# Mixture of experts on one Trainium2 core: the expert loop written out, and the last tiles of one expert placed among the first products of the next

## The chip, the cores and the metric

The program runs on one core of a Trainium2 chip. A core has TensorE (PE; its weight loads are shown apart as PEld), VectorE (DVE), ScalarE (ACT), GpSimd (POOL) and SyncE (SP), which work through their own instruction streams and meet at semaphores. The metric is the device time of one execution in microseconds (us), taken as the median of several.

## What is computed

The reference is one block with gated cross-attention and a gated mixture of experts, for 16 sequences of 256 tokens with 512 features (4096 tokens). The change touches only the second half:

```python
# x: 4096 tokens x 512, after the attention residual; xt = layernorm(x)
scores = softmax(xt @ Wr)                    # 8 experts
G, idx = top_k(scores.T, k=1024)             # each expert picks 1024 tokens
h   = gelu(einsum("ekd,edh->ekh", xt[idx], W1) + b1)   # 512 -> 2048
X_e = einsum("ekh,ehd->ekd", h, W2) + b2               # 2048 -> 512
out[idx] += G * X_e
x = x + tanh(g_ffn) * out
```

## The kernel before

Attention and routing fill the first 944 us of the span. Then come the eight experts, one after another, which are the subject here. All matrix work is in float32 split into a high and a low part, so that one product is three matmuls (high*high, high*low, low*high) on 128x128 weights and 512 columns.

**Layer 1** of an expert has eight pairs `p` (two blocks of 128 hidden units each, for both halves of the tokens). A pair is made of seven products in the manner of Strassen, `product(e, p, 0)` to `product(e, p, 6)`, six matmuls each. They go to PSUM banks 0 to 2 (`ACC`). ScalarE copies the first (`keep_first`), VectorE makes five sums of them (`sum_of(n, 1)` to `(n, 5)`), ScalarE applies gelu to each. Product 4 waits for sum 1, product 5 for sum 2, products 1 and 2 of the next pair for sums 4 and 5.

**Weights of layer 1.** For every pair SyncE loads 512 KB (`load_pair`, `raw1`), VectorE makes four sums of them (`w1_sum`, tile `w_sums`), ScalarE makes the high parts (`w1_high`, part 0 and part 1, the second from `w_sums`), VectorE the low parts (`w1_low`, part 0 and part 1). The end of `w1_low(e, p, 1)` raises `w1_ready`, for which `product(e, p, 0)` waits.

**Layer 2** has 32 steps `s`, each with 256 KB of weights (`load_rows`, `w2_high`, `w2_low`) and one block of activations (`h_high`, `h_low`), both in rings of three buffers. One step is four tiles of 128 tokens, three matmuls each. Steps 0 to 15 (first 512 tokens, banks 4 to 7) run between the products of pairs 1 to 7; steps 16 to 31 (second 512 tokens, banks 0 to 3) run alone after pair 7. `layer2_end` joins steps 30 and 31, so that each of its four tiles has six matmuls. ScalarE reads a finished bank with `y_scale`, VectorE adds the bias with `y_add`, GpSimd scatters the rows to the output with an indirect DMA. Banks 0, 1 and 2 are the ones that products 0, 1 and 2 of the next expert open, so each of these waits for its `y_scale` (`y_scaled`).

**The tokens of the next expert** are prepared under layer 2: `find_tokens` (VectorE) and `place_tokens` (TensorE, 8 small matmuls each) under the pairs, `gather` (GpSimd), `turn_tokens` (transposes), `x_copy`, `x_high`, `x_sum`, `x_low` in the stretch without products.

Nothing reorders this: every engine executes the order in which the code is written out. The helper `experts` runs the body of an expert seven times in a hardware loop (`Fori`, branch at L1180) and writes out the eighth.

In the rows, L1714 is a matmul of a product, L1724 one of layer 2, L1774 one of `place_tokens`; on VectorE L1550 is `sum_of`, L1491 to L1498 `w1_sum`, L1511 `w1_low` part 1, L1479 `x_sum`, L1457 `x_low`, L1558 `y_add`, L1526 and L1518 `h_low` and `w2_low`; on ScalarE L1352 is `y_scale`, L1300 `w1_high` part 1, L1318 and L1307 `h_high` and `w2_high`, L1325 `keep_first`.

Of the kernel before, what the change touches and what calls it, by code (L numbers as in the profile page):

```python
# [14 lines left out]
P = 128  # L15
# [10 lines left out]
HB = DI // P  # L26
# [6 lines left out]
STILES = SLOTS // P  # L33
# [1058 lines left out]
PAIRS = HB // 2  # L1092
STEPS = 2 * HB
# [12 lines left out]
def expert_phase(nc, a, out, rows_dram, ident, tanh_g, raw1, raw2, w1_in, w2_in, index, b1, numbers, psum, sb_all,  # L1106
# [7 lines left out]
    with ctx:  # L1114
# [63 lines left out]
        def experts(eng, expert):  # L1178

            with eng.Fori(0, LAST_E) as e:  # L1180
                expert(e, False)
            expert(LAST_E, True)

        @block.sync
        def _(sp):
            def expert(e, last):
                for p in range(PAIRS):
                    if p + 2 < PAIRS or not last:
                        sp.wait_ge(w1_ready, PAIRS * e + p + 1)
                        sp.sem_inc(passed)  # L1190
                        load_pair(sp, a, raw1, w1_in, e + (p + 2) // PAIRS, (p + 2) % PAIRS)
                    for s in (2 * p, 2 * p + 1):
                        sp.wait_ge(w2_ready, STEPS * e + s + 1)
                        sp.sem_inc(passed)
                        load_rows(sp, a, raw2, w2_in, e, s + 2)
                    if p == 3:
                        sp.wait_ge(y_out, 8 * e + 8)
                        sp.sem_inc(passed)
                        sp.dma_start(b2[:], a["L0_ffn_b2"][e].partition_broadcast(P)).then_inc(b2_in, 16)
                for s in range(HB, STEPS):  # L1200
                    if s + 2 < STEPS or not last:
                        sp.wait_ge(w2_ready, STEPS * e + s + 1)
                        sp.sem_inc(passed)
                        load_rows(sp, a, raw2, w2_in, e + (s + 2) // STEPS, (s + 2) % STEPS)

            experts(sp, expert)

        @block.gpsimd
        def _(pool):
# [33 lines left out]
            def expert(e, last):  # L1243
                if not last:
# [15 lines left out]
        def _(act):  # L1260
# [106 lines left out]
            x_high(0, T4, 1, 0)  # L1367

            def expert(e, last):
                for p in range(PAIRS):  # L1370
                    n = PAIRS * e + p
                    keep_first(n)
                    if p + 1 < PAIRS:
                        w1_high(e, p + 1, 0)
                    w2_high(e, 2 * p)
                    if p + 1 < PAIRS:
                        w1_high(e, p + 1, 1)
                    gelu_first(e, p)
                    h_high(e, 2 * p)
                    gelu_sum(e, p, 3, h_second[:, 2 * p + 1], 2 * p + 1)  # L1380
                    gelu_sum(e, p, 4, h_first[1][:], 2 * p + 1)
                    h_high(e, 2 * p + 1)
                    w2_high(e, 2 * p + 1)
                    gelu_sum(e, p, 5, h_second[:, 2 * p], 2 * p)
# [32 lines left out]
                for t in range(STILES):  # L1417
                    y_scale(e, 1, t)
# [4 lines left out]
        def _(dve):  # L1423
# [177 lines left out]
            x_low(0, T4, 1, 0)  # L1601

            def expert(e, last):
                for p in range(PAIRS):
                    n = PAIRS * e + p
                    if p + 1 < PAIRS:
                        w1_sum(e, p + 1)
                    sum_of(n, 1, p)
                    if p + 1 < PAIRS:
                        w1_low(e, p + 1, 0)  # L1610
                    w2_low(e, 2 * p)
                    sum_of(n, 2, p)
                    sum_of(n, 3, p)
                    h_low(e, 2 * p)
                    if p + 1 < PAIRS:
                        w1_low(e, p + 1, 1)
                    sum_of(n, 4, p)
                    if p == 0:
                        gates_second(e)
                    if not last and p < 4:  # L1620
                        find_tokens(e, 2 * p)
                        find_tokens(e, 2 * p + 1)
                    if not last and p == 5:
                        found_tokens(e)
                    sum_of(n, 5, p)
                    h_low(e, 2 * p + 1)
                    w2_low(e, 2 * p + 1)
                for r in range(HB + 2):
# [36 lines left out]
                for t in range(STILES):  # L1665
                    y_add(e, 1, t)
# [4 lines left out]
        def _(pe):  # L1671
# [60 lines left out]
            def layer2_tiles(e, s, tiles, last=False):  # L1732
# [3 lines left out]
                for t in tiles:  # L1736
                    if s == 0 and t == 0:
                        pe.wait_ge(x_copied, 8 * e + 8)
                    if s == HB:
                        if t == 0:  # L1740
                            pe.wait_ge(h_done, 4 * PAIRS * (e + 1) - 3)
                        elif t < 3:
                            pe.wait_ge(sums, 5 * PAIRS * (e + 1) + t - 2 + 5)
                        elif not last:
                            pe.wait_ge(found_out, e + 1)
# [7 lines left out]
            def layer2_end(e):  # L1753

                layer2_wait(e, STEPS - 2)
                layer2_wait(e, STEPS - 1)
                for t in range(STILES):
# [24 lines left out]
            def expert(e, last):  # L1782
                for p in range(PAIRS):
                    before, after = 2 * p - 2, 2 * p - 1
                    product(e, p, 0)
                    product(e, p, 1)
                    product(e, p, 2)
                    if not last and 1 <= p <= 4:
                        place_tokens(e, 2 * p - 2)
                        place_tokens(e, 2 * p - 1)  # L1790
                    product(e, p, 3)
                    product(e, p, 4)
                    if p > 0:
                        layer2_tiles(e, before, (0, 1))
                    product(e, p, 5)
                    if p > 0:
                        layer2_tiles(e, before, (2, 3))
                    product(e, p, 6)
                    if p > 0:
                        layer2_tiles(e, after, (0, 1, 2, 3))  # L1800
                for r in range(HB):
                    layer2_tiles(e, HB - 2 + r, (0, 1, 2, 3), last)
# [6 lines left out]
                layer2_end(e)  # L1809
# [20 lines left out]
```

## Time and profile before

| | us |
|---|---|
| median of 3 runs | 2338.19 |
| lowest and highest | 2335.06, 2341.09 |
| the profiled execution | 2345.22 |
| its span in the trace | 2343.1 |
| busy: PE, PEld, DVE, ACT, POOL | 2195.1, 1894.1, 1416.2, 1245.8, 414.3 |

A row of the timeline gives start, duration, engine, line, operation and operands, and in brackets how long the engine had been idle before it and what ended that. The profile's ends of matmuls are modelled: matmuls overlap, so their pace is read from the difference of two starts.

### The profile page before, as it was taken

Reading aid. Unit: us, or ns where it says so; the run is one execution under the profiler, and the core shown is the slowest. Engines: PE = TensorE matmul, PEld = TensorE weight load, DVE = VectorE, ACT = ScalarE, POOL = GpSimd, SP = SyncE. Lnnn points to the kernel's source line nnn. Section 1 sums busy time; section 2 is a strip of 40 time slices with the busy share of each in tenths; the row PEclk is TensorE's granted clock in tenths of the full one; section 3 lists DMA queues with packets and bytes.
Section 4 is the critical chain, followed back from the end, with each engine's and each line's share of the span. In section 5 each row is a group of like instructions: output and inputs, shape, how many; then the busy total and the mean of one; then the engine's idle time right before and its main releaser. Section 6 shows DMA issues by size and latency. Waiting matters only on the chain.

```text
span 2343.1 us, 42611 instructions
## 1 busy us (share of the span) xinstructions
PE 2195.1 (94%) x12247; PEld 1894.1 (81%) x12247; DVE 1416.2 (60%) x3437; ACT 1245.8 (53%) x2349; POOL 414.3 (18%) x375
## 2 busy tenths in 40 slices
PE   6999999999999971899999999999999999999997
PEld 5999999999999960688788788788788788788886
DVE  3455545555545537765866866866767757757654
ACT  3566655565556620545555546546546546546543
POOL 2122322222232121002102102102102102102102
PEclk8899999999999965899999999999999999999999
DMA  4344434344333311134324424334334334334314
GB/s 155 90 118 132 122 99 117 110 124 122 111 110 113 99 66 46 52 96 114 87 94 118 96 85 120 92 95 113 92 95 114 87 95 122 78 95 122 95 47 97
DMA packets 147745, 236.28 MB, mean 101 GB/s; under 512 B 21312, under 2 KB 54224, under 8 KB 147536
## 3 DMA queue, kind: packets, MB, share of 16 engines
q1 hardware_dynamic: 132880, 199.50, 29.2%
q0 software_dynamic: 14656, 34.37, 7.7%
q8 instruction: 85, 1.39, 0.2%
q14 instruction: 124, 1.02, 0.1%
HBM read 149.77 MB, written 33.69 MB: 78 GB/s over the span
## 4 chain that ended last, share of the span: by engine, by line
PE 54%; DVE 3%; issue 2%; ACT 0%; DVEq 0%; POOL 0%; ACTq 0%; POOLq 0%
PE bank L1724 28%; PE bank L1714 24%; PE bank L1688 1%; DVE h_second L1550 1%; DVE y L1558 0%; DVE x_lo L1457 0%; PE bank L1774 0%; DVE h_lo L1526 0%; DVE h_first L1550 0%; DVE w_lo L1518 0%; POOL out_x L1233 0%; ACT y L1352 0%; ACT w_hi L1307 0%; DVE column L144 0%; DVE token L149 0%
## 5 line engine op out<-in xcount | busy, mean ns | idle before, releaser
L1724 PE MATMUL bank<-w_hi,h_hi 128*128 128x512 f32 x1024 | 401.9, 392 | 2.5 <-DVE w_lo L1518 2.4
L1724 PE MATMUL bank<-w_hi,h_lo 128*128 128x512 f32 x1024 | 399.0, 390 | 0.0
L1724 PE MATMUL bank<-w_lo,h_hi 128*128 128x512 f32 x1024 | 398.9, 390 | 0.0
L1714 PE MATMUL bank<-x_hi,w_hi 128*128 128x512 f32 x896 | 358.2, 400 | 25.5 <-DVE h_second L1550 15.3
L1714 PE MATMUL bank<-x_hi,w_lo 128*128 128x512 f32 x896 | 350.6, 391 | 0.0
L1714 PE MATMUL bank<-x_lo,w_hi 128*128 128x512 f32 x896 | 350.4, 391 | 0.0
L499 DVE CUSTOM_DVE_ANT_0 E<-bank,mask 128x128 f32<-128x128 f32 (+1 forms) x512 | 162.7, 355 | 241.0 <-PE bank L658 238.8
L473 ACT ACTIVATE ET<-bank 128x384 f32<-128x384 f32 x256 | 124.3, 486 | 217.9 <-PE bank L667 217.5
L1714 PEld LDWEIGHTS bank<-x_hi,w_hi 128*128 128x128 f32 x896 | 169.0, 189 | 75.4 <-DVE h_second L1550 28.1
L1724 PEld LDWEIGHTS bank<-w_hi,h_hi 128*128 128x128 f32 x1024 | 192.4, 188 | 43.9 <-DVE h_lo L1526 3.5
L1724 PEld LDWEIGHTS bank<-w_hi,h_lo 128*128 128x128 f32 x1024 | 192.3, 188 | 40.2
L1724 PEld LDWEIGHTS bank<-w_lo,h_hi 128*128 128x128 f32 x1024 | 192.4, 188 | 38.7
L1714 PEld LDWEIGHTS bank<-x_hi,w_lo 128*128 128x128 f32 x896 | 168.9, 189 | 36.3
L1714 PEld LDWEIGHTS bank<-x_lo,w_hi 128*128 128x128 f32 x896 | 169.3, 189 | 33.0
L1518 DVE TENSOR_TENSOR w_lo<-w_raw,w_hi 128x512 fp32r<-128x512 f32 x256 | 175.5, 686 | 17.1 <-ACT w_hi L1307 16.8
L1214 POOL COPY picks_in<-index 128x4 uint32 (+1 forms) x16 | 5.1, 321 | 935.9 <-DVE index L1583 565.5
L1307 ACT ACTIVATE w_hi<-w_raw 128x512 fp32r<-128x512 f32 x256 | 158.5, 619 | 19.1 <-DMA w_raw<-in_L_ffn_W 18.8
L1233 POOL DMA_INDIRECT out_x<-y,picks_out x64 | 120.2, 1879 | 257.5 <-DVE y L1558 235.7
L1341 ACT ACTIVATE h_second<-h_second,b 128x512 f32<-128x512 f32 x128 | 92.8, 725 | 126.3 <-DVE h_second L1550 126.0
L667 PE MATMUL bank<-ident,E 128*128 128x128 f32 x768 | 136.0, 288 | 15.9 <-ACT E L418 15.8
L1526 DVE TENSOR_TENSOR h_lo<-h_second,h_hi 128x512 fp32r<-128x512 f32 x128 | 88.4, 691 | 100.7 <-ACT h_hi L1318 99.0
L1318 ACT ACTIVATE h_hi<-h_second 128x512 fp32r<-128x512 f32 x128 | 80.9, 632 | 115.9 <-PE bank L1724 101.1
(232 smaller groups left out, 4787.7 us busy)
## 6 DMA issues: line engine op xcount, KB each, us to landing
w_raw<-in_L_ffn_W SPq DMA_DIRECT2D x256, 256.0 KB, 2.7
w_raw<-in_L_ffn_W SPq DMA_DIRECT2D x64, 512.0 KB, 4.1
K_stacked<-KT_hi SPq DMA_DIRECT2D x256, 64.0 KB, 2.2
Q_stacked<-QT_hi SPq DMA_DIRECT2D x256, 64.0 KB, 2.0
token_rows<-rows SPq DMA_DIRECT2D x16, 520.0 KB, 3.2
xin<-in_x SPq DMA_DIRECT2D x16, 512.0 KB, 3.6
cin<-in_ctx SPq DMA_DIRECT2D x16, 512.0 KB, 4.7
K_stacked<-KT_lo SPq DMA_DIRECT2D x128, 64.0 KB, 2.0
```

The source lines that it names most:

```text
L473: act.activation(ET[n % 2][:], PT[n % 2][:, 0:3 * P], ACT.Copy).then_inc(et_done, 1)
L499: ins = dve.tensor_tensor_reduce(out=E[e][:, lo:hi], in0=S[e][:, lo:hi], in1=mask[:, (1 - t) * P:2 * P], scale=-SCALE, scalar=-MASKED, op0 ...
L667: ins = pe.transpose(PT[n % 2][:, k * P:(k + 1) * P], E[n % 2][:, k * P:(k + 1) * P], ident[:])
L1233: pool.indirect_dma_start(out=out_rows, out_offset=bass.IndirectOffsetOnAxis(ap=picks_out[th][:, t:t + 1], axis=0), in_=y[:, t, :], in_off ...
L1307: act.activation(w2_hi[s % RING][:], raw2[s % 2][:], ACT.Copy).then_inc(w2_hi_done, 1)
L1318: act.activation(h_hi[s % RING][:], src[:] if s < HB else src, ACT.Copy).then_inc(h_hi_done, 1)
L1341: act.activation(tile, tile, ACT.Gelu, bias=b1[:, bass.ds(e, 1), m]).then_inc(h_done, 1)
L1518: dve.tensor_tensor(w2_lo[s % RING][:], raw2[s % 2][:], w2_hi[s % RING][:].bitcast(F32), ALU.subtract).then_inc(w2_ready, 1)
L1526: dve.tensor_tensor(h_lo[s % RING][:], src, h_hi[s % RING][:].bitcast(F32), ALU.subtract).then_inc(h_ready, 1)
L1550: dve.tensor_tensor(to, x, z, op).then_inc(sums, 1)
L1714: ins = pe.matmul(ACC[at][:, :], l[:, k, :], r[:, x, k, :], start=(at in OPEN and i == 0), stop=(i == 5), skip_group_check=True)
L1724: return pe.matmul((R, Q)[th][t][:, :], x[s % RING][:, cols], w[s % RING][:, :], start=(m == 0 and n == 0), stop=(m == HB - 1 and n == 2))
```

## The change

1. `experts` no longer loops: all eight experts are written out. The code of an expert is cut into `first_half` (the eight pairs) and `second_half` (layer 2 without products), and `expert(e, f)` is now the second half of `e` followed by the first half of `f = e + 1`.
2. TensorE: of `layer2_end`, tiles 0 and 1 stand before product 0 of the next expert, tile 2 behind product 0, tile 3 behind product 4. `place_tokens` goes from pairs 1 to 4 to pairs 2 to 5.
3. ScalarE: `w1_high` of the next expert's pair 1 is moved ahead of the four `y_scale`, which are spread over pair 0; `w2_high` of step 0 goes behind the last of them.
4. VectorE: `w1_sum` of the next expert's pair 1 is moved between the `x_low`; the four `y_add` go to pairs 1 to 3, `gates_second` from pair 0 to pair 4, `find_tokens` from pairs 0 to 3 to pairs 1 to 4, `found_tokens` from pair 5 to pair 6; in pair 0 `w2_low` of step 0 goes behind sum 3.
5. SyncE: the loads of the next expert's pairs 0 and 1 are issued ahead of layer-2 rows 18 and 19 instead of in pairs 6 and 7.

```diff
-            with eng.Fori(0, LAST_E) as e:
-                expert(e, False)
-            expert(LAST_E, True)
+            expert(None, 0)
+            for e in range(LAST_E):
+                expert(e, e + 1)
+            expert(LAST_E, None)
...
 (SyncE)
+                    for s in range(HB, STEPS):
+                        if f is not None and s < HB + 2:
+                            load_pair(sp, a, raw1, w1_in, f, s - HB)
...
 (ScalarE, first_half(e, f))
+                    if p == 0 and e is not None:
+                        y_scale(e, 1, 0)
+                        y_scale(e, 1, 1)
                     keep_first(n)
+                    if p == 0 and e is not None:
+                        y_scale(e, 1, 2)
...
+                    gelu_first(f, p)
+                    if p == 0:
+                        if e is not None:
+                            y_scale(e, 1, 3)
+                        w2_high(f, 0)
+                    h_high(f, 2 * p)
...
 (ScalarE, second_half, r == 16)
                         x_high(e + 1, T4, 1, 0)
+                        w1_high(e + 1, 1, 0)
+                        w1_high(e + 1, 1, 1)
...
 (VectorE, first_half)
                     sum_of(n, 3, p)
+                    if p == 0:
+                        w2_low(f, 0)
+                    h_low(f, 2 * p)
                     if p + 1 < PAIRS:
+                        w1_low(f, p + 1, 1)
                     sum_of(n, 4, p)
...
+                    if e is not None and 0 < p < 4:
+                        if p == 1:
+                            y_add(e, 1, 0)
+                        y_add(e, 1, p)
...
 (VectorE, second_half)
                         x_low(e + 1, T2, 1, 1)
+                        w1_sum(e + 1, 1)
...
 (TensorE, first_half)
+                    if p == 0 and e is not None:
+                        layer2_end(e, (0, 1))
+                    product(f, p, 0)
+                    if p == 0 and e is not None:
+                        layer2_end(e, (2,))
+                    product(f, p, 1)
+                    product(f, p, 2)
...
+                    product(f, p, 3)
+                    product(f, p, 4)
+                    if p == 0 and e is not None:
+                        layer2_end(e, (3,))
```

ScalarE where one expert ends and the next begins, before (bank0 to bank3 are the finished layer-2 tiles, w1_hi1 the high parts of pair 1):

```order
L1283 ACTIVATE x_hi<-xs 128x1024
L1346 REGISTER_ALU
L1349 REGISTER_ALU
L1352 ACTIVATE y<-bank0,gate1 128x512
L1346 REGISTER_ALU
L1352 ACTIVATE y<-bank1,gate1 128x512
L1346 REGISTER_ALU
L1352 ACTIVATE y<-bank2,gate1 128x512
L1348 REGISTER_ALU
L1352 ACTIVATE y<-bank3,gate1 128x512
L1180 REGISTER_ALU
L1180 COMPARE_AND_BRANCH
```

The same place after:

```order
L1294 ACTIVATE x_hi<-xs 128x1024 x3
L1305 ACTIVATE w1_hi1<-w1_raw1 128x512
L1307 ACTIVATE w1_hi1<-w1_raw1 128x256
L1311 ACTIVATE w1_hi1<-w_sums 128x1024
L1363 ACTIVATE y<-bank0,gate1 128x512
L1363 ACTIVATE y<-bank1,gate1 128x512
L1336 ACTIVATE first_product<-bank0 128x512
L1363 ACTIVATE y<-bank2,gate1 128x512
L1345 ACTIVATE h_first0<-bank0,b1 128x512
L1363 ACTIVATE y<-bank3,gate1 128x512
L1318 ACTIVATE w2_hi0<-w2_raw0 128x512
L1329 ACTIVATE h_hi0<-h_first0 128x512
```

The three `w1_hi1` rows now stand ahead of the first `y`, and the `y` of bank 3 ahead of `w2_hi0` and `h_hi0`.

VectorE at the end of an expert after the change (before, the four `x_lo` stood together, then the four `y`, and `w_sums` behind the branch):

```order
L1554 TENSOR_TENSOR w2_lo1<-w2_raw1,w2_hi1 128x512
L1515 TENSOR_TENSOR xs<-xs 128x2x512
L1493 TENSOR_TENSOR x_lo<-xs,x_hi 128x1024 x2
L1527 TENSOR_TENSOR w_sums<-w1_raw1 128x256
L1528 TENSOR_TENSOR w_sums<-w1_raw1 128x256
L1531 TENSOR_TENSOR w_sums<-w_sums,w1_raw1 128x256
L1534 TENSOR_TENSOR w_sums<-w_sums,w1_raw1 128x256
L1493 TENSOR_TENSOR x_lo<-xs,x_hi 128x1024 x2
```

`w_sums` of pair 1 now ends behind two of the four `x_lo`, and no `y` row stands there.

VectorE in pair 0 before, from sum 1 to sum 4:

```order
L1550 TENSOR_TENSOR h_second<-first_product,bank1 128x512
L1507 TENSOR_TENSOR w1_lo1<-w1_raw1,w1_hi1 128x512
L1509 TENSOR_TENSOR w1_lo1<-w1_raw1,w1_hi1 128x256
L1518 TENSOR_TENSOR w2_lo0<-w2_raw0,w2_hi0 128x512
L1550 TENSOR_TENSOR h_second<-bank1,first_product 128x512
L1550 TENSOR_TENSOR h_second<-h_second,bank2 128x512
L1526 TENSOR_TENSOR h_lo0<-h_first0,h_hi0 128x512
L1511 TENSOR_TENSOR w1_lo1<-w_sums,w1_hi1 128x1024
L1550 TENSOR_TENSOR h_first1<-bank1,first_product 128x512
```

And after:

```order
L1586 TENSOR_TENSOR h_second<-first_product,bank1 128x512
L1543 TENSOR_TENSOR w1_lo1<-w1_raw1,w1_hi1 128x512
L1545 TENSOR_TENSOR w1_lo1<-w1_raw1,w1_hi1 128x256
L1586 TENSOR_TENSOR h_second<-bank1,first_product 128x512
L1586 TENSOR_TENSOR h_second<-h_second,bank2 128x512
L1554 TENSOR_TENSOR w2_lo0<-w2_raw0,w2_hi0 128x512
L1562 TENSOR_TENSOR h_lo0<-h_first0,h_hi0 128x512
L1547 TENSOR_TENSOR w1_lo1<-w_sums,w1_hi1 128x1024
L1586 TENSOR_TENSOR h_first1<-bank1,first_product 128x512
```

`w2_lo0` went from ahead of sum 2 to behind sum 3; `w1_lo1` from `w_sums` still stands behind it and `h_lo0`.

## Rows read from the trace of the kernel before

**Rows 1.** The page: busy time of each engine, share of the span, instructions.

```profile
PE 2195.1 (94%) x12247; PEld 1894.1 (81%) x12247; DVE 1416.2 (60%) x3437; ACT 1245.8 (53%) x2349; POOL 414.3 (18%) x375
```

**Rows 2.** The chain of work that ended last: start, us, what.

```profile
1070.32 16.32 PE bank L1724 x72
```

**Rows 3.** Timeline of TensorE, end of the second expert, first pair of the third.

```profile
1293.67 0.47 PE L1724 MATMUL bank<-w_hi,h_hi 128*128 128x512 f32 x1 [0.19 <-DVE w_lo L1518]
...
1299.78 0.49 PE L1714 MATMUL bank<-x_hi,w_hi 128*128 128x512 f32 x1 [0.41 <-issue]
...
1306.12 0.50 PE L1714 MATMUL bank<-x_hi,w_hi 128*128 128x512 f32 x1 [0.61 <-DVE h_second L1550]
...
1308.67 0.51 PE L1714 MATMUL bank<-x_hi,w_hi 128*128 128x512 f32 x1 [0.90 <-DVE h_second L1550]
...
1315.21 0.50 PE L1714 MATMUL bank<-x_hi,w_hi 128*128 128x512 f32 x1 [0.77 <-DVE h_second L1550]
...
1316.70 0.36 PE L1774 MATMUL bank<-token,slot 128*128 128x16 bf16 x8
...
1320.08 0.39 PE L1724 MATMUL bank<-w_hi,h_hi 128*128 128x512 f32 x1
```

**Rows 4.** The same for the sixth and seventh expert (loop), then the seventh and eighth.

```profile
1986.58 0.47 PE L1724 MATMUL bank<-w_hi,h_hi 128*128 128x512 f32 x1 [0.52 <-DVE w_lo L1518]
...
2012.84 0.39 PE L1724 MATMUL bank<-w_hi,h_hi 128*128 128x512 f32 x1
...
2159.42 0.47 PE L1724 MATMUL bank<-w_hi,h_hi 128*128 128x512 f32 x1
...
2182.75 0.39 PE L1724 MATMUL bank<-w_hi,h_hi 128*128 128x512 f32 x1
```

**Rows 5.** Timeline of VectorE around the same border as rows 3.

```profile
1293.44 1.22 DVE L1479 TENSOR_TENSOR xs<-xs 128x1024 f32<-128x1024 f32 x1
1294.57 4.62 DVE L1457 TENSOR_TENSOR x_lo<-xs,x_hi 128x1024 fp32r<-128x1024 f32 x4
...
1303.80 0.42 DVE L1491 TENSOR_TENSOR w_sums<-w_raw 128x256 f32<-128x256 f32 x1 [1.95 <-issue]
...
1309.36 0.69 DVE L1526 TENSOR_TENSOR h_lo<-h_first,h_hi 128x512 fp32r<-128x512 f32 x1
1309.96 1.22 DVE L1511 TENSOR_TENSOR w_lo<-w_sums,w_hi 128x1024 fp32r<-128x1024 f32 x1
```

**Rows 6.** Timeline of ScalarE around the same border.

```profile
1286.10 0.63 ACT L1307 ACTIVATE w_hi<-w_raw 128x512 fp32r<-128x512 f32 x1
...
1299.52 0.69 ACT L1352 ACTIVATE y<-bank,gate 128x512 f32<-128x512 f32 x1 [0.67 <-PE bank L1724]
...
1305.58 1.06 ACT L1300 ACTIVATE w_hi<-w_sums 128x1024 fp32r<-128x1024 f32 x1 [0.74 <-DVE w_sums L1498]
1306.55 0.67 ACT L1334 ACTIVATE h_first<-bank,b 128x512 f32<-128x512 f32 x1
```

**Rows 7.** Busy time by stretches in the attention part; the last columns are clock, DMA share, GB/s.

```profile
303.00:306.00 3.00, 0.96 (x9) 0.96 (x9) 1.14 (x5) 1.72 (x5) 0.28 (x1) 1.00 0.46 113
306.00:309.00 3.00, 2.94 (x17) 2.83 (x17) 2.31 (x9) 2.00 (x5) 0.00 (x0) 0.61 0.44 108
309.00:312.00 3.00, 3.00 (x24) 3.00 (x24) 0.98 (x5) 2.32 (x6) 0.00 (x0) 0.82 0.24 59
```

**Rows 8.** Timeline of TensorE in that stretch, and in the first expert.

```profile
305.04 0.55 PE L667 MATMUL bank<-ident,E 128*128 128x128 f32 x3 [2.09 <-ACT E L418]
...
952.98 0.79 PE L1714 MATMUL bank<-x_hi,w_hi 128*128 128x512 f32 x1 [6.80 <-DVE x_lo L1457]
...
958.26 0.57 PE L1714 MATMUL bank<-x_hi,w_hi 128*128 128x512 f32 x1
```

**Rows 9.** DMA issues of the page: count, KB each, us to landing.

```profile
w_raw<-in_L_ffn_W SPq DMA_DIRECT2D x256, 256.0 KB, 2.7
w_raw<-in_L_ffn_W SPq DMA_DIRECT2D x64, 512.0 KB, 4.1
```

More of the change, by code:

```diff
@@ L1196, in expert @@
[L1196 to L1204, printed above, removed]
+                        sp.dma_start(b2[:], a["L0_ffn_b2"][f].partition_broadcast(P)).then_inc(b2_in, 16)
@@ new lines, in expert @@
+            def expert(e, f):
+                if e is not None:
+                    for s in range(HB, STEPS):
+                        if f is not None and s < HB + 2:
+                            load_pair(sp, a, raw1, w1_in, f, s - HB)
+                        if s + 2 < STEPS or f is not None:
+                            sp.wait_ge(w2_ready, STEPS * e + s + 1)
+                            sp.sem_inc(passed)
+                            load_rows(sp, a, raw2, w2_in, e + (s + 2) // STEPS, (s + 2) % STEPS)
+                if f is not None:
+                    first_half(f)
@@ L1241, in _, with expert @@
             gather(0, 1)
-            def expert(e, last):
-                if not last:
+            def expert(e, f):
+                if e is None:
+                    return
+                if f is not None:
                     pool.wait_ge(index_set, e + 1)
@@ L1416, in expert @@
                         x_high(e + 1, T4, 1, 0)
-                for t in range(STILES):
-                    y_scale(e, 1, t)
+                        w1_high(e + 1, 1, 0)
+                        w1_high(e + 1, 1, 1)
+                if last:
+                    for t in range(STILES):
+                        y_scale(e, 1, t)
+            def expert(e, f):
+                if e is not None:
+                    second_half(e, f is None)
+                if f is not None:
+                    first_half(e, f)
             experts(act, expert)
@@ L1664, in expert @@
                         x_low(e + 1, T4, 1, 0)
-                for t in range(STILES):
-                    y_add(e, 1, t)
+                if last:
+                    for t in range(STILES):
+                        y_add(e, 1, t)
+            def expert(e, f):
+                if e is not None:
+                    second_half(e, f is None)
+                if f is not None:
+                    first_half(e, f)
             experts(dve, expert)
@@ L1730, in layer2_wait, with layer2_tiles @@
                 pe.wait_ge(w2_ready, STEPS * e + s + 1)
-            def layer2_tiles(e, s, tiles, last=False):
+            def layer2_tiles(e, s, tiles):
                 if 0 in tiles:
@@ L1743, in layer2_tiles @@
                             pe.wait_ge(sums, 5 * PAIRS * (e + 1) + t - 2 + 5)
-                        elif not last:
+                        elif e < LAST_E:
                             pe.wait_ge(found_out, e + 1)
@@ L1751, in layer2_tiles, with layer2_end @@
                     ins.then_inc(step_done, 1)
[L1753 to L1757, printed above, removed]
+            def layer2_end(e, tiles):
+                if 0 in tiles:
+                    layer2_wait(e, STEPS - 2)
+                    layer2_wait(e, STEPS - 1)
+                for t in tiles:
                     for n in range(3):
@@ L1808, in expert @@
                         turn_tokens(e + 1, 1, 2 * (r - 10) + 1)
-                layer2_end(e)
+                if last:
+                    layer2_end(e, (0, 1, 2, 3))
+            def expert(e, f):
+                if e is not None:
+                    second_half(e, f is None)
+                if f is not None:
+                    first_half(e, f)
             experts(pe, expert)
```

109 lines of the change are left out of this document (56 added, 53 removed).

## The prediction

> **What bounds the kernel now.** I first read the page: TensorE is busy for 2195.1 of 2343.1 us, VectorE for 1416.2 [rows 1]. The reader is to see that only idle TensorE can be won. The chain of waits then gives its pace: 72 matmuls of 512 columns start within 16.32 us, 0.227 us each [rows 2]. That is the floor of every stretch without a wait.
>
> Third, the timeline of TensorE where one expert ends and the next begins. From the first matmul of the joined last steps to the first layer-2 matmul in pair 1 there are 96 large matmuls (24 of layer 2, 42 of pair 0, 30 of pair 1), so 21.8 us at that pace. The loop's second border takes 1320.08 - 1293.67 = 26.4 us [rows 3], its sixth 26.3, the last one, behind the loop and so in straight code, 23.3 [rows 4]. So a border of the loop loses 4.5 us and the last 1.5. Rows 3 name the parts: 0.41 us "issue" ahead of product 0 (the branch), 0.61 ahead of product 4 (sum 1 is late, because `w1_sum` started only at 1303.80, behind 1.95 us of "issue" on VectorE [rows 5]), 0.90 ahead of product 5 (it must wait for a sum of product 4), 0.77 ahead of product 2 of pair 1 (sum 5 is late behind `find_tokens`); each restart costs 0.1 to 0.2 more. About 0.3 is the work of `place_tokens`, which the change only puts elsewhere [rows 3]. What can be won is thus six times 4.2 and once 1.5, 27 us. The transposes and the rest of an expert show no such wait.
>
> **What the change removes.** The branch goes (0.41, and 1.95 on VectorE). Tile 3 between products 4 and 5 is six matmuls, 1.36 us, more than the 0.90 it is to cover. `find_tokens` and `y_add` leave pair 0, so sum 5 is in time. All of the 27 us would go if nothing new were late.
>
> **What comes in its place, first wait.** Product 0 opens bank 0 and must wait until ScalarE's `y_scale` has read tile 0 out of it. Before, all four tiles lay between; now only tile 1 does. That would do, if ScalarE were free: `y_scale` needs 0.69 us [rows 6]. But the order of ScalarE has `w1_high` part 1 of pair 1 ahead of it, and that waits for `w1_sum`, which on VectorE now stands behind `x_sum`, two `x_low`. I carry the rows of the second border over, since nothing before it changes. VectorE starts `x_sum` at 1293.44, the first `x_low` at 1294.57, and one `x_low` takes (4.62 - 1.22) / 3 = 1.13, so `w1_sum` starts at 1296.8 [rows 5]. From the start of `w1_sum` to the start of `w1_high` part 1 it was 1305.58 - 1303.80 = 1.78, and ScalarE's next instruction came 0.97 later [rows 5, 6]: `y_scale` starts at 1299.6, ends at 1300.3, and with the 0.1 that a semaphore takes product 0 starts at 1300.4. TensorE is through with tiles 0 and 1 at 1293.67 + 12 x 0.227 + 0.1 for the restart = 1296.5. **It stands idle for 3.9 us**, and 0.1 goes on the restart: 4.0.
>
> **Second wait.** Product 0 of pair 1 waits for `w1_low` part 1 of pair 1. On VectorE that stands behind `w2_low` and `h_low` of step 0, whose high parts ScalarE makes only after the `y_scale` of tile 3. Counted from the end of tile 3 on TensorE: `y_scale` starts at +0.3 (24 matmuls from 1293.67 end at 1299.2, `y_scale` starts at 1299.52 [rows 3, 6]); ScalarE's instructions follow one another 0.09 before the end of the last one, so `w2_high` (0.63) starts at +0.9 and ends at +1.54; VectorE then takes `w2_low` at about +1.66, `h_low` at +2.26 (0.60 apart [rows 5]), `w1_low` at +2.86, which takes 1.22, and TensorE can go on at +4.2. It had only products 5 and 6 in between, 2.7 us. **Idle 1.45**, with the restart 1.55. Before, `w1_low` started at 1309.96, long before its use.
>
> **Third wait.** Sums 4 and 5 of pair 0 shift by as much. Behind them VectorE waits for ScalarE's high part of step 1, and then has `h_low`, `w2_low`, `w1_sum` (1.66) and sum 1 of pair 1. I make that +10.1 against product 4 of pair 1 at +9.7: 0.4 with the restart. The bounds are 0 and 1.
>
> **Sum at full clock.** A border then takes 21.8 + 0.1 + 4.0 + 1.55 + 0.4 = 27.8, and 0.3 for `place_tokens` elsewhere: 28.1 against 26.35, six times 1.75 = 10.5; the last 27.8 against 23.3, 4.5. Together **15 us more**. The first expert has no tiles to place: it loses its waits of pair 0 and gets 0.3 to 0.4 at two of the places above; I take 0.
>
> **The clock.** An idle stretch of 2.09 us of TensorE at 305.04 [rows 8], with 0.96 us of work in three, was followed by stretches at granted clocks of 0.61 and 0.82 [rows 7], so (0.39 + 0.18) x 3 = 1.7 us of full clock lost, before it was back at 2.4 GHz. After the idle 6.8 us ahead of 952.98, twelve matmuls took 5.28 us instead of 2.72, a loss of 2.6 [rows 8]. A wait of 3.9 us lies between, so I expect the fall to 1.2 GHz at all seven borders: 7 x 1.7 = **12 us**, bounds 0 and 7 x 2.6 = 18. The waits of 0.9 us never did it. The stretch at half speed lies in product 0, tile 2 and product 1, where TensorE is the bound.
>
> The Trainium skill (TensorE: Matmul & The Clock Gate, "What's actually happening") says that half rate is the state into which the engine falls after an idle stretch, and that activity lifts it. Read strictly, as a stretch without any activity at all, it would spare most borders here, since the phase would have to fit; the sum would be some 10 us lower. Rows 7 and 8 show the fall after a pause with work in the same stretch.
>
> **Edits that I cost at nothing.** `y_add` (0.7 us each), `find_tokens` and `place_tokens` move into pairs that have layer-2 tiles between their products: sum 5 there has 12 matmuls and two products, 5.4 us, before anyone needs it, and pair 1, the fullest, adds some 4 us on VectorE. Cover gone, it would be 1 us per border. The scatters follow the `y_add` and no product waits for them; `gather` starts a pair later, with 15 us and more to spare. SyncE's two pair loads now run ahead of rows 18 and 19: a load of 512 KB lands 1.4 us later than one of 256 KB [rows 9], so the bounds are 0 and 1.4 per border; I take 0, since conversion runs two steps ahead of TensorE, and keep 7 x 1.4 = 10 for the range.
>
> **Sum.** 15 + 12 = 27 us. The profiled execution took 2345.2 us (span 2343.1), 7 more than the median of 2338.2; it would become 2372, the median **2365**.
>
> **The rivals.** (a) *The waits come, the clock does not fall*: 2338 + 15 = 2353. For it speaks that dense matmuls stand on both sides of the wait, unlike at 305 us; against it the 2.09 that sufficed there. (b) *Faster*: `y_scale` of tile 0 is not held up, since `w1_sum` is done before TensorE has finished tile 1. Then the first wait and the fall are gone, 7 x 1.95 of the other two remain, and 27 - 14 = 13 are won: 2325. It decides at a first wait of 2 us: below, seven borders lose less than the 27 us of before. For it speaks that my times are carried over from an order with a branch; against it that VectorE has no idle time from 1293.44 to the second `x_low`, and that 1.9 us is more than any single duration there. (c) *Late weights on top*: rows 18 and 19 hold up layer 2 by up to 1.4 us per expert: 2375. (d) *No difference*: the first wait comes out near 2 us and without a fall: 2338.
>
> **How the numbers follow.** Forecast 0.66, (a) 0.14, (c) 0.07, (b) 0.08, (d) 0.05. The range leaves out (b) and (d): down to (a) with the first wait one us shorter, 2353 - 7 = 2346; up to the forecast with the higher clock loss, 2371, and part of (c): 2377. A difference of under 0.3%, 7 us, counts as none, about what a measurement of this kernel can tell. Faster 0.08, same 0.06, slower 0.86.
>
> **What would show it.** In the timeline after: TensorE idle 3 to 4 us ahead of the product behind tiles 0 and 1, released by ScalarE's `y`, and there ScalarE waiting for `w_sums`; 1 to 2 us ahead of product 0 of pair 1, released by `w_lo`; matmuls 0.43 us apart behind the first; no idle "issue" at borders, none ahead of product 5 or of product 2 of pair 1. From the first tile to pair 1's first layer-2 matmul 29 to 30 us instead of 26.4. The prediction is wrong if `y_scale` of tile 0 starts right behind its tile, or if all of this stands there and the granted clock stays at 1.00.

## The result and the profile after

| | before | after |
|---|---|---|
| median, us | 2339.5 (4 runs) | 2372.2 (4 runs) |
| lowest and highest | 2335.06, 2341.09 | 2364.81, 2375.78 |
| the profiled execution, us | 2345.22 | 2369.76 |
| its span | 2343.1 | 2368.0 |
| from product 1 of the first expert to the end | 1390.1 | 1420.0 |
| of that, the seven borders together | 181.4 | 209.9 |

The ratio is 1.0148, with a 95% interval of 1.0123 to 1.0174: the changed kernel is 1.5% slower. Forecast were 2365 us, a range of 2346 to 2377, and "slower" with 0.86.

The line before the last is the measure that the rest of this text goes by. Attention and routing are the same code in every kernel here, and yet product 1 of the first expert starts at 952.98 us in the trace of before [rows 8] and between 941.76 and 950.39 in all others. That scatter hides what a few us in the experts do; a stretch that begins at that product leaves it out. I call it the expert part. It grew by 29.9 us. It comes from one trace of each kernel, and its differences from the kernel before are up to 7 us away from those of the medians (e1). The last line counts only the borders, each from the first matmul of the joined steps to the first layer-2 matmul of pair 1; it grew by 28.5 us. Where the clock holds, borders written in the same way agree within 0.2 us in one trace, so this is the finest measure here.

The page of the kernel after:

```profile
PE 2203.0 (93%) x12247; PEld 1902.0 (80%) x12247; DVE 1414.5 (60%) x3437; ACT 1242.8 (52%) x2349; POOL 408.4 (17%) x375
```

Busy times are those of before [rows 1]; TensorE's has grown by 8 us with the same 12247 matmuls, the first sign that some ran slower. What it waited for from 1000 us on (total, times, longest):

```profile
PE bank L1770 <- ACT y L1363: 26.2, 7, 3.8
PE bank L1770 <- DVE w_lo L1547: 8.8, 7, 1.3
PE bank L1780 <- DVE w_lo L1554: 3.2, 4, 1.4
```

Two rows with seven times each, one per border: 3.7 us for `y_scale` (now L1363) and 1.26 us for `w1_low` part 1 (L1547). Before, no border has the second, and one of seven has an idle time ahead of product 0 that the profile puts down to `y_scale` (1.28 us at 1820.21). (L1770 is now a product, L1780 layer 2.)

The timeline of TensorE at the second border, the one of rows 3:

```profile
1292.81 0.47 PE L1780 MATMUL bank<-w_hi,h_hi 128*128 128x512 f32 x1
...
1295.42 0.39 PE L1780 MATMUL bank<-w_hi,h_lo 128*128 128x512 f32 x1
1299.54 0.77 PE L1770 MATMUL bank<-x_hi,w_hi 128*128 128x512 f32 x1 [3.73 <-ACT y L1363]
1300.11 0.63 PE L1770 MATMUL bank<-x_lo,w_hi 128*128 128x512 f32 x1
...
1301.81 0.63 PE L1770 MATMUL bank<-x_hi,w_lo 128*128 128x512 f32 x1
1302.24 0.46 PE L1780 MATMUL bank<-w_hi,h_hi 128*128 128x512 f32 x1
...
1312.99 0.39 PE L1770 MATMUL bank<-x_hi,w_lo 128*128 128x512 f32 x1
1314.64 0.50 PE L1770 MATMUL bank<-x_hi,w_hi 128*128 128x512 f32 x1 [1.26 <-DVE w_lo L1547]
...
1321.97 0.39 PE L1780 MATMUL bank<-w_hi,h_hi 128*128 128x512 f32 x1
```

The last of the 12 matmuls of tiles 0 and 1 starts at 1295.42, then TensorE is idle for 3.73 us. Product 0 runs with 0.43 us between starts, half the pace. There is no idle time ahead of product 5 and none ahead of product 2 of pair 1, where rows 3 had 0.90 and 0.77, and no "issue" at the border. From the first matmul of the joined steps to the first layer-2 matmul of pair 1 it is 29.2 us, against 26.4 [rows 3]; at the last border:

```profile
2177.94 0.47 PE L1780 MATMUL bank<-w_hi,h_hi 128*128 128x512 f32 x1 [0.53 <-DVE w_lo L1554]
2184.68 0.76 PE L1770 MATMUL bank<-x_hi,w_hi 128*128 128x512 f32 x1 [3.77 <-ACT y L1363]
2200.87 0.50 PE L1770 MATMUL bank<-x_hi,w_hi 128*128 128x512 f32 x1 [1.26 <-DVE w_lo L1547]
2208.20 0.39 PE L1780 MATMUL bank<-w_hi,h_hi 128*128 128x512 f32 x1
```

30.3 us against 23.3 [rows 4].

Why `y_scale` is late is told by VectorE and ScalarE at the same border. VectorE:

```profile
1292.58 1.22 DVE L1515 TENSOR_TENSOR xs<-xs 128x1024 f32<-128x1024 f32 x1
1293.71 2.35 DVE L1493 TENSOR_TENSOR x_lo<-xs,x_hi 128x1024 fp32r<-128x1024 f32 x2
1295.98 0.42 DVE L1527 TENSOR_TENSOR w_sums<-w_raw 128x256 f32<-128x256 f32 x1
...
1297.22 0.43 DVE L1534 TENSOR_TENSOR w_sums<-w_sums,w_raw 128x256 f32<-128x256 f32 x1
```

ScalarE:

```profile
1294.87 0.62 ACT L1305 ACTIVATE w_hi<-w_raw 128x512 fp32r<-128x512 f32 x1
1295.39 0.40 ACT L1307 ACTIVATE w_hi<-w_raw 128x256 fp32r<-128x256 f32 x1
1297.77 1.06 ACT L1311 ACTIVATE w_hi<-w_sums 128x1024 fp32r<-128x1024 f32 x1 [1.97 <-DVE w_sums L1534]
1298.73 1.25 ACT L1363 ACTIVATE y<-bank,gate 128x512 f32<-128x512 f32 x2
...
1310.80 0.69 ACT L1363 ACTIVATE y<-bank,gate 128x512 f32<-128x512 f32 x1 [2.05 <-PE bank L1780]
1311.39 0.62 ACT L1318 ACTIVATE w_hi<-w_raw 128x512 fp32r<-128x512 f32 x1
1311.91 0.62 ACT L1329 ACTIVATE h_hi<-h_first 128x512 fp32r<-128x512 f32 x1
```

ScalarE itself stands idle for 1.97 us, waiting for `w_sums`, with a finished tile 0 behind it in its queue. The two `y` of tiles 0 and 1 come only at 1298.73. The last three rows are the chain behind tile 3 which holds up `w1_low`.

The clock, by stretches of 3 us (the last columns are granted clock, DMA share, GB/s):

```profile
1295.00:1298.00 3.00, 0.81 (x4) 0.34 (x2) 2.85 (x6) 1.03 (x3) 0.00 (x0) 1.00 0.53 178
1298.00:1301.00 3.00, 1.46 (x4) 1.20 (x5) 1.92 (x2) 1.98 (x3) 0.00 (x0) 0.66 0.00 0
1301.00:1304.00 3.00, 3.00 (x12) 2.40 (x11) 0.00 (x0) 0.60 (x2) 0.00 (x0) 0.77 0.00 0
```

Counting the starts 0.43 us apart behind the first wait gives 13, 5, 7, 12, 11, 7 and 10 at the seven borders, 65 in all. Each loses 0.2 us: 13.0 us. (e4 will show 15.0 for the whole of the slow stretches.)

### The profile page after: what moved, and what is told of

It is laid out like the page before. It is cut to its first block, busy times and chain, and to the rows that moved or that the text cites. A ratio compares the mean times of both kernels' runs of the same rounds, so it can differ in the third digit from the quotient of the medians.

```text
span 2368.0 us, 38695 instructions
## 1 busy us (share of the span) xinstructions
PE 2203.0 (93%) x12247; PEld 1902.0 (80%) x12247; DVE 1414.5 (60%) x3437; ACT 1242.8 (52%) x2349; POOL 408.4 (17%) x375
## 4 chain that ended last, share of the span: by engine, by line
PE 52%; DVE 4%; issue 3%; ACT 1%; DMA 0%; POOL 0%; DVEq 0%; ACTq 0%; SPq 0%; POOLq 0%
PE bank L1780 27%; PE bank L1770 24%; PE bank L1744 1%; DVE w_lo L1554 1%; DVE x_lo L1493 1%; DVE h_lo L1562 0%; DMA w_raw<-in_L_ffn_W 0%; DVE xs L1515 0%; ACT h_hi L1329 0%; DVE w_sums L1531 0%; DVE h_second L1586 0%; ACT y L1363 0%; ACT h_first L1352 0%; ACT w_hi L1318 0%; PE bank L1831 0%
## 5 line engine op out<-in xcount | busy, mean ns | idle before, releaser
L1780 PE MATMUL bank<-w_hi,h_hi 128*128 128x512 f32 x1024 | 404.5, 395 | 3.6 <-DVE w_lo L1554 3.2
L1780 PE MATMUL bank<-w_lo,h_hi 128*128 128x512 f32 x1024 | 401.4, 392 | 0.0
L1780 PE MATMUL bank<-w_hi,h_lo 128*128 128x512 f32 x1024 | 401.3, 392 | 0.0
L1770 PE MATMUL bank<-x_hi,w_hi 128*128 128x512 f32 x896 | 359.6, 401 | 43.3 <-ACT y L1363 26.2
L1770 PE MATMUL bank<-x_lo,w_hi 128*128 128x512 f32 x896 | 353.4, 394 | 0.0
L1770 PE MATMUL bank<-x_hi,w_lo 128*128 128x512 f32 x896 | 353.2, 394 | 0.0
L1770 PEld LDWEIGHTS bank<-x_hi,w_hi 128*128 128x128 f32 x896 | 171.0, 191 | 88.8 <-issue 31.1
L1780 PEld LDWEIGHTS bank<-w_hi,h_hi 128*128 128x128 f32 x1024 | 194.1, 190 | 45.7 <-DVE h_lo L1562 4.8
L1780 PEld LDWEIGHTS bank<-w_hi,h_lo 128*128 128x128 f32 x1024 | 193.9, 189 | 41.0
L1780 PEld LDWEIGHTS bank<-w_lo,h_hi 128*128 128x128 f32 x1024 | 194.1, 190 | 39.6
L1242 POOL DMA_INDIRECT out_x<-y,picks_out x64 | 114.4, 1787 | 590.7 <-DVE y L1594 559.3
L1770 PEld LDWEIGHTS bank<-x_hi,w_lo 128*128 128x128 f32 x896 | 170.8, 191 | 37.2
L1770 PEld LDWEIGHTS bank<-x_lo,w_hi 128*128 128x128 f32 x896 | 171.0, 191 | 34.2
L417 ACT ACTIVATE E<-E,least 128x128 f32<-128x128 f32 x256 | 102.1, 399 | 58.8 <-DVE least L499 54.7
```

The costliest lines, as they stand in the source:

```text
L417: act.activation(E[e][:, 0:P], E[e][:, 0:P], ACT.Exp, bias=least[e][:, 0:1], scale=-1.0)
L1242: pool.indirect_dma_start(out=out_rows, out_offset=bass.IndirectOffsetOnAxis(ap=picks_out[th][:, t:t + 1], axis=0), in_=y[:, t, :], in_off ...
L1770: ins = pe.matmul(ACC[at][:, :], l[:, k, :], r[:, x, k, :], start=(at in OPEN and i == 0), stop=(i == 5), skip_group_check=True)
L1780: return pe.matmul((R, Q)[th][t][:, :], x[s % RING][:, cols], w[s % RING][:, :], start=(m == 0 and n == 0), stop=(m == HB - 1 and n == 2))
```

## The experiments

Theory: the loss is made of three things that can be taken away one by one. A wait for `y_scale`, which stands behind a high part that waits for `w_sums` (7 x 4.0 = 28 us); the fall of the clock that this wait brings (13); and a wait for `w1_low`, which stands behind the chain of tile 3 (7 x 1.5 = 10.6). Together 52 us, which eat the 27 us won and 25 more; the expert part shows 30. The rivals: one tile is too little work to cover `y_scale` in any order; VectorE is the bound in pair 0; the slow matmuls have another cause; the written-out code costs something of its own; the moved loads do.

### e1: high parts behind the first y_scale

```diff
 (ScalarE, first_half, p == 0)
                         y_scale(e, 1, 0)
+                        w1_high(f, 1, 0)
                         y_scale(e, 1, 1)
+                        w1_high(f, 1, 1)
                     keep_first(n)
 (second_half, r == 16)
-                        w1_high(e + 1, 1, 0)
-                        w1_high(e + 1, 1, 1)
```

> One edit to the changed kernel: on ScalarE the high parts of the next expert's pair 1 go behind the first y_scale (part 0) and behind the second (part 1), instead of ahead of all four. Theory: product 0 is late only because y_scale of tile 0 stands behind the high part that waits for w_sums. Then the idle 3.7 us ahead of product 0 goes at all seven borders (7 x 4.0 = 28 us), and with it the fall of the clock (13.0 us by the count of matmuls 0.43 us apart in the changed kernel): 2372 - 41 = 2331. The 1.3 us ahead of product 0 of pair 1 stay. Rival: tile 0 must be read anyway and one tile is too little to cover it, whatever stands ahead: idle of 1 us or more stays there, and the time above 2350.

Measured: 2328.3 us, ratio to the kernel before 0.998 (0.9962 to 0.9997). The expert part is 1378.1, 41.9 us less than after (40.2 of them at the borders), where 41 were expected. Against the kernel before it is 12.0 us less, while the medians differ by only 5; that gap is not explained. ScalarE at the second border:

```profile
1284.78 0.67 ACT L1363 ACTIVATE y<-bank,gate 128x512 f32<-128x512 f32 x1
1285.35 0.62 ACT L1305 ACTIVATE w_hi<-w_raw 128x512 fp32r<-128x512 f32 x1
...
1287.67 1.07 ACT L1311 ACTIVATE w_hi<-w_sums 128x1024 fp32r<-128x1024 f32 x1 [0.82 <-DVE w_sums L1534]
```

and TensorE there:

```profile
1285.33 0.39 PE L1780 MATMUL bank<-w_hi,h_lo 128*128 128x512 f32 x1
1285.59 0.47 PE L1770 MATMUL bank<-x_hi,w_hi 128*128 128x512 f32 x1
...
1299.64 0.50 PE L1770 MATMUL bank<-x_hi,w_hi 128*128 128x512 f32 x1 [1.26 <-DVE w_lo L1547]
```

Product 0 follows tile 1 at once. One tile covers `y_scale`, as long as nothing stands ahead of it. The second wait stays at 1.26 us, seven times, and no slow stretch is left at a border.

### e2: low part of the sums first

```diff
 (VectorE, first_half, behind sum 3)
                     if p == 0:
+                        w1_low(f, 1, 1)
                         w2_low(f, 0)
                     h_low(f, 2 * p)
-                    if p + 1 < PAIRS:
+                    if 0 < p < PAIRS - 1:
                         w1_low(f, p + 1, 1)
```

> One edit to the changed kernel: on VectorE in pair 0 the low part of the next pair's w_sums (w1_low part 1) goes ahead of w2_low and h_low of step 0. Theory: the idle 1.26 us ahead of product 0 of pair 1 goes (1.42 us between starts, with the slow restart 1.5): 7 x 1.5 = 10.6 less, 2361.5; the first wait and the clock stay as they are. Rival: VectorE is the bound in pair 0, so the wait only moves to sums 4 and 5 (products 1 and 2 of pair 1): no change.

Measured: 2356.7 us, ratio 1.0098 (1.0072 to 1.0124). The expert part is 1410.2, 9.8 us less than after. TensorE in that stretch:

```profile
1294.95 0.48 PE L1771 MATMUL bank<-x_hi,w_hi 128*128 128x512 f32 x1 [3.73 <-ACT y L1363]
...
1315.01 0.50 PE L1771 MATMUL bank<-x_hi,w_hi 128*128 128x512 f32 x1 [0.35 <-DVE h_second L1586]
```

The wait for `w1_low` is gone, the first is untouched. A small one has grown, 0.35 us ahead of product 4 of pair 1: the third wait of the prediction, which had been 0.05 idle and 0.2 between starts.

### e3: both

> Edits e1 and e2 together. Theory: the two waits are independent, so 2372 - 41 - 10.6 = 2320, 0.8% below the kernel before, no idle of TensorE over 0.3 us in the first pairs. Rival: once the first wait is gone the second grows, since tile 3 comes earlier against the chain behind it: 2325 to 2335.

Measured: 2314.9 us, ratio 0.9932 (0.9909 to 0.9954). Expert part 1370.2, 49.8 less than after: 41.9 and 9.8 add up to 51.7 (at the borders 40.2 and 8.4, together 48.1), so the two waits are nearly independent. The changed kernel with two orders mended is faster than the one before. By its ratio it is no faster than the kernel before with nothing but its loop written out (e5, 0.993).

### e4: the wait filled with matmuls

```diff
 (TensorE, first_half, p == 0)
                         layer2_end(e, (0, 1))
+                        pe.wait_ge(x_copied, 8 * f + 8)
+                        for _ in range(16):
+                            pe.matmul(R[0][:, :], h_hi[(STEPS - 1) % RING][:, 0:P], w2_hi[(STEPS - 1) % RING][:, :],
+                                      start=True, stop=True)
```

> The changed kernel with 16 more matmuls of 512 columns between tile 1 and product 0, into bank 4, which nothing reads before it is opened anew: TensorE works 3.6 of the 3.9 us in which it would stand idle. The result is the same. Theory: what the idle time costs beyond itself is the clock, which falls because TensorE stood still: no matmuls 0.43 us apart behind product 0, granted clock 1.00 at the borders, 2372 - 13 = 2359. Rival: the slow stretch has another cause (the products at the border read operands that other engines write at the time): it stays, 2372 or more.

Measured: 2352.9 us, ratio 1.0087 (1.0061 to 1.0114). Expert part 1405.5, 14.5 less than after with 112 matmuls more; the borders alone are 15.0 less (194.9). TensorE at the first border:

```profile
1114.14 3.79 PE L1847 MATMUL bank<-w_hi,h_hi 128*128 128x512 f32 x16
1118.08 0.47 PE L1770 MATMUL bank<-x_hi,w_hi 128*128 128x512 f32 x1 [0.15 <-ACT y L1363]
1118.39 0.40 PE L1770 MATMUL bank<-x_lo,w_hi 128*128 128x512 f32 x1
```

and its clock there, where the kernel after has 0.58 and 0.50 (1121 to 1127, around its product 0 at 1122.14):

```profile
1115.00:1118.00 3.00, 2.93 (x13) 2.08 (x12) 2.85 (x5) 1.70 (x3) 0.00 (x0) 1.00 0.03 10
1118.00:1121.00 3.00, 2.92 (x13) 2.46 (x14) 0.45 (x1) 1.11 (x2) 0.00 (x0) 1.00 0.00 0
```

Product 0 starts at its fixed moment as before, only now at full pace, with the same operands and neighbours. So the slow stretch comes from standing still. It costs 15.0 us over the seven borders, 2 more than the count of 13.0, which leaves out the starts at the ends of each slow stretch (after the wait at 1299.54 the first two matmuls of the kernel after are 0.57 us apart, here 0.31).

### e5: only the loop written out

```diff
 (the kernel before)
-            with eng.Fori(0, LAST_E) as e:
+            for e in range(LAST_E):
                 expert(e, False)
```

> The kernel before with one edit: the loop over seven experts is written out, no work is moved. Theory: at the six borders of the loop the 0.4 to 1.3 us ahead of product 0 and the late first sum (0.4 to 0.6 ahead of product 4) go, as at the last border, which had neither: 6 x 1.2 = 7 us less, 0.3%. The waits ahead of product 5 (0.90) and of product 2 of pair 1 (0.77) stay. Rival: straight code has to be fetched too, and what the branch cost comes back as other idle 'issue' time: no change.

Measured: 2325.0 us, ratio 0.993 (0.9905 to 0.9955). Expert part 1379.2, 10.9 us less than before. At the six borders inside the loop it is 8.1 less, 1.35 each (25.0 instead of 26.3 us), where 7 were expected; the last border, straight code in both, is the same. The other 2.8 lie outside the borders, where the traces of the other kernels differ by 2.5 among themselves, and are not explained. VectorE at the second border has no "issue" time any more (compare 1303.80 in rows 5):

```profile
1288.86 2.74 DVE L1558 SCALAR_TENSOR_TENSOR y<-b,gate,y 128x512 f32<-128x512 f32 x4
1291.51 0.42 DVE L1491 TENSOR_TENSOR w_sums<-w_raw 128x256 f32<-128x256 f32 x1
```

and of the four waits in rows 3 two are left:

```profile
1296.91 0.47 PE L1714 MATMUL bank<-x_hi,w_hi 128*128 128x512 f32 x1 [0.99 <-DVE h_second L1550]
...
1303.53 0.50 PE L1714 MATMUL bank<-x_hi,w_hi 128*128 128x512 f32 x1 [0.91 <-DVE h_second L1550]
```

Straight code costs nothing that shows. This part of the change alone is a gain of 0.7%, so the moves cost 1420.0 - 1379.2 = 41 us.

### e6: tiles together again

```diff
 (TensorE, first_half, p == 0)
-                        layer2_end(e, (0, 1))
+                        layer2_end(e, (0, 1, 2, 3))
                     product(f, p, 0)
-                    if p == 0 and e is not None:
-                        layer2_end(e, (2,))
...
-                    if p == 0 and e is not None:
-                        layer2_end(e, (3,))
```

> The changed kernel with one part undone: on TensorE all four tiles of the last two steps stand ahead of product 0 again; the orders of ScalarE and VectorE stay as changed. Theory: the first wait is a fixed moment (w_sums, high part, y_scale), so 2.7 us more work in front leaves 1.0 to 1.2 of the 3.7 us, and at that length the clock does not fall (13 us); tile 3 is early, so the wait of 1.26 ahead of pair 1 shrinks to 0.3; the 0.9 us ahead of product 5 come back. Per border 4 to 5 us less: ratio to the kernel before 1.00 (0.995 to 1.005). Rival: interleaving the tiles is what costs: then all waits but the 0.9 go, ratio 0.99.

Measured: 2336.1 us, ratio 0.998 (0.9964 to 0.9996). Expert part 1387.7, 32.3 less than after; the borders are 30.9 less, 4.4 each. TensorE:

```profile
1288.37 0.47 PE L1770 MATMUL bank<-x_hi,w_hi 128*128 128x512 f32 x1 [1.05 <-ACT y L1363]
...
1296.81 0.47 PE L1770 MATMUL bank<-x_hi,w_hi 128*128 128x512 f32 x1 [0.99 <-DVE h_second L1586]
```

With 2.7 us more work in front, the first wait shrinks from 3.73 to 1.05, and the clock stays. The wait ahead of pair 1 shrinks to 0.25 between starts (1299.41 to 1299.89, idle 0.09), close to the 0.3 expected; the 0.99 ahead of product 5 is back. The rival, that interleaving itself costs, fails: the wait for `y_scale` is there with all four tiles in front, only shorter.

### e7: sums earlier

```diff
 (VectorE, second_half, r == 15)
                         x_sum(e + 1, T4)
+                        w1_sum(e + 1, 1)
                         x_low(e + 1, T1, 0, 0)
 (r == 16)
                         x_low(e + 1, T2, 1, 1)
-                        w1_sum(e + 1, 1)
```

> The changed kernel with w_sums of the next expert's pair 1 two x_low (2.27 us) earlier on VectorE. Theory: the idle time ahead of product 0 falls by just that, from 3.73 to 1.5 us, at seven borders (16 us), and an idle stretch of 1.5 us is too short for the clock to fall, as the 1.26 us one is (13 us): 29 less, 1.2% (ratio 1.0025 to the kernel before). Rival: the clock falls with 1.5 us as well: 16 less, ratio 1.008. Rival: another instruction sets the wait: it does not move.

Measured: 2338.3 us, ratio 0.9991 (0.9972 to 1.001). Expert part 1389.4, 30.6 less than after, where 29 were expected.

```profile
1294.52 0.47 PE L1770 MATMUL bank<-x_hi,w_hi 128*128 128x512 f32 x1 [1.66 <-ACT y L1363]
...
1308.26 0.50 PE L1770 MATMUL bank<-x_hi,w_hi 128*128 128x512 f32 x1 [1.26 <-DVE w_lo L1547]
```

The wait falls from 3.73 to 1.66, by 2.07 for a shift of 2.27, and the clock stays. The borders are 29.7 us less: 14.5 are idle time, and the other 15.2 agree with the 15.0 that e4 gives for the clock.

### e8: sums in the gap

```diff
 (VectorE, first_half, on top of e3)
                     sum_of(n, 5, p)
+                    if p == 0:
+                        dve.wait_ge(w1_ready, PAIRS * f + 2)
+                        dve.sem_inc(passed)
+                        w1_sum(f, 2)
                     h_low(f, 2 * p + 1)
 (w1_sum(f, p + 1) ahead of sum 1 now from pair 2 on)
```

> e3 with w_sums of pair 2 put ahead of h_low of step 1 in pair 0, into the 1.17 us in which VectorE waits there for ScalarE. Theory: the last idle time at a border, 0.33 us ahead of product 4 of pair 1, goes: 8 x 0.4 = 3 us less than e3, ratio to the kernel before 0.992. Rival: h_low of step 1 is then late by 0.5 us and something behind it waits: no change against e3 (0.9932).

Measured: 2311.7 us, ratio 0.9883 (0.9854 to 0.9912). Expert part 1365.5, 4.7 less than e3 (3 were expected). From 1000 us on TensorE has one kind of wait left:

```profile
PE bank L1785 <- DVE w_lo L1554: 2.0, 4, 0.8
```

This is the fastest version found, 1.2% faster than the kernel before and 2.6% faster than the one after.

### e9: the same with the tiles together

e6's edit on top of e8.

> e8 with one part undone: all four tiles of the last two steps stand ahead of product 0 again, so that only the written-out loop and the new orders of ScalarE and VectorE are left. It shows what placing tiles between the products brings by itself, once it causes no wait. Theory: it brings the 0.99 us ahead of product 5 and its restart, 1.15 per border, nothing else: expert part (from product 1 of the first expert to the end) 8 us longer than in e8, 1373.5 against 1365.5. Rival: tiles between products also cover the sums of pair 0; without them more waits appear: 15 us or more longer.

Measured: 2320.3 us, ratio 0.9934 (0.9911 to 0.9957). Expert part 1376.3, 10.8 more than e8. Each border has the 0.99 us ahead of product 5 again, and the seven together are 8.3 longer (165.7 against 157.4); the rest lies mostly in the irregular waits ahead of the joined steps (`w_lo`), which vary by a few us from trace to trace. So placing tiles between products is worth about 8 us, once nothing waits on it, and the idea of the change was right.

### e10: the loads back

```diff
 (SyncE, on top of e8)
-                        if f is not None and s < HB + 2:
-                            load_pair(sp, a, raw1, w1_in, f, s - HB)
...
-                    if p + 2 < PAIRS:
-                        load_pair(sp, a, raw1, w1_in, f, p + 2)
+                    if p + 2 < PAIRS or f < LAST_E:
+                        load_pair(sp, a, raw1, w1_in, f + (p + 2) // PAIRS, (p + 2) % PAIRS)
```

> e8 with SyncE's part of the change undone: the loads of the next expert's pairs 0 and 1 are issued in pairs 6 and 7 again. The prediction took their move at nothing, with a bound of 1.4 us per expert. Theory: nothing changes in the expert part (1365.5, within 1 us), and the waits of 0.2 to 1.0 us ahead of the joined steps (w_lo) stay as irregular as they are in the kernel before. Rival: those waits come from the moved loads: they go at most borders, 2 to 3 us less.

Measured: 2312.0 us, ratio 0.9892 (0.9861 to 0.9924), the same as e8. Expert part 1367.8. The waits ahead of the joined steps did not go:

```profile
PE bank L1783 <- DVE w_lo L1552: 4.5, 6, 1.3
```

2.5 us more than in e8, about what the expert part is longer by; the borders are the same, 157.4. The moved loads cost nothing that shows, and those waits have another cause, which stays open.

### e11: the wait filled in part

e4 with 5 matmuls instead of 16.

> e4 with 5 instead of 16 additional matmuls ahead of product 0: TensorE stands still for 3.73 - 5 x 0.227 = 2.6 us at each border. The result is the same. Known so far: 3.73 us idle was followed by half clock at all seven borders, 1.65 and 1.26 us at none. Theory: 2.6 is long enough at most borders, since 2.09 us sufficed once in the attention part, where the work around was less dense: slow stretches at 4 or more of seven, expert part 1413 to 1420. Rival: between dense matmuls it takes over 3 us: none, 1407.

Measured: 2356.6 us, ratio 1.0092 (1.0057 to 1.0126). From product 1 to the end 1410.0. With 2.6 us idle the clock fell at three borders of seven. At the second it did not:

```profile
1294.63 0.47 PE L1770 MATMUL bank<-x_hi,w_hi 128*128 128x512 f32 x1 [2.64 <-ACT y L1363]
...
1295.17 0.40 PE L1770 MATMUL bank<-x_hi,w_lo 128*128 128x512 f32 x1
```

and at the third it did, in the middle of product 0:

```profile
1469.44 0.47 PE L1770 MATMUL bank<-x_hi,w_hi 128*128 128x512 f32 x1 [2.60 <-ACT y L1363]
...
1470.22 0.51 PE L1770 MATMUL bank<-x_hi,w_hi 128*128 128x512 f32 x1
1470.53 0.63 PE L1770 MATMUL bank<-x_lo,w_hi 128*128 128x512 f32 x1
```

Neither side was right: four or more were expected, or none. The length of the pause alone does not decide at 2.6 us.

## Why the prediction was right, and where it missed

- **What could be won, 27 us.** The waits of rows 3 are gone after the change, but that alone does not give their sum. e8, in which nothing new waits, has borders 24.0 us shorter than before (157.4 against 181.4), 3 less than forecast: each takes 22.5 us and not the 21.8 of the floor. Written out alone, the loop gave 8.1 of it (e5). That the rest of an expert shows no such wait was read too kindly: ahead of the joined steps the trace of before has 0.2 to 0.6 us at six borders (0.19 in rows 3), and they stay.
- **First wait.** Forecast 3.9 us between starts, measured 3.89 (idle 3.73) at the second border, 3.88 to 3.93 at all seven. e1 and e7 show that the cause is the one named: the place of `w1_high` part 1 ahead of `y_scale`, and the moment of `w_sums`.
- **Second wait.** Forecast 1.45 idle, measured 1.26 (1.42 between starts), by the named cause (e2).
- **Third wait.** Forecast 0.4 with the restart, bounds 0 and 1; measured 0.2 between starts, 0.3 with the restart. It becomes 0.35 idle when the second wait goes (e2, e3).
- **Clock.** Forecast a fall at seven borders and 12 us. It fell at seven, and e4, which shows the cause, puts the price at 15.0: right in kind, 3 us too small, since the 1.7 us per border came from another place [rows 7] and it is 2.1 here. Rival (a), the same waits at full clock, is refuted for 3.7 us; for waits of up to 1.66 us the clock does hold (e6, e7).
- **Edits costed at nothing.** The loads: shown (e10), and with them rival (c), late weights, falls. `y_add`, `find_tokens` and `place_tokens` in later pairs: no wait of TensorE stands in pairs 1 to 7 in the trace after, but for the second and the third wait.
- **The sum.** 27 us were forecast and the expert part shows 29.9. At full clock the borders were to grow by 13.2 (six times 27.8 against 26.35, once against 23.3); e4 against the kernel before gives 13.5. The clock adds 15.0 where 12 were forecast. Outside the borders it is 1.4, where 1.8 were put down for `place_tokens`; the irregular waits there are as large, so no run shows that it is `place_tokens`. The 3 us missing are thus the term of the clock. The medians differ by 32.7, with an interval of about 29 to 41 us; what goes beyond 30 lies within the scatter of the part that the change does not touch. The range held 2372.2, the point of 2365 was 7 us low.
- **The rule on the clock.** The Trainium skill (TensorE: Matmul & The Clock Gate, "What's actually happening") says that an idle stretch brings half rate and activity lifts it. The trace agrees: half pace behind 3.73 us idle, full pace in e4. The strict reading that I weighed, by which most borders would be spared, does not hold here: none was, and in e11 the clock fell at three borders even after 2.6 us.
- **Rival (b), faster,** priced the kernel without the first wait and the fall at 13 us less than before. e1 is that kernel: 12.0 less in the expert part, 5 by the medians. It set a first wait of 2 us as the point from which it decides. e7, at 1.66, comes out level with the kernel before (0.9991), so the point was about right.

## What to carry to other kernels

Where an engine works through its queue in order, cutting the work that covers a step shows what else stands ahead of that step: here a prefetch for later, moved up by one pair, waited 2 us for another engine while a finished tile stood behind it, and TensorE waited for that tile. So when tiles are interleaved, read the queues of the engines that free the banks first, and put what is needed soonest in front; two such swaps turned 1.5% slower into 0.7% faster, no more than writing the loop out gives by itself, and a third made it 1.2% faster. And price a long idle time of TensorE with the clock that can fall behind it: here 3.7 us idle cost 5.7 per border (e1), and at 2.6 us the clock fell in three cases of seven.

## What the runs showed of the hardware

- Idle times of TensorE between dense matmuls: after 3.73 us the clock fell at 7 of 7 borders, and at all seven of e2 again; after 2.6 us at 3 of 7 (e11), after 1.66, 1.26 and 1.05 us at none. Yet after 2.09 us it fell once in the attention part [rows 7, 8]. I had expected 2.6 us to be enough at most borders.
- Writing a loop of seven passes out, five engines wide, brought 8.1 us at the six borders inside the loop, 1.35 us each. In the traces of before 0.8 to 1.3 us of it are idle time of TensorE ahead of products 0 and 4. The 1.7 to 2.0 us of "issue" on VectorE are longer, but reach TensorE only through the sum that product 4 waits for.
- The same attention and routing code put the start of product 1 up to 11 us apart in the traces (941.76 to 952.98), more than most edits here are worth. Comparing stretches that begin at the same instruction told apart what the medians could not.
